# Second attention layer computed transposed, and part of its MLP in three fp32r products, in a graph attention kernel on 8 cores

## The edit

In layer 2 the attention product puts out o with features on the partitions and nodes along the free axis: two products of 128 columns for each graph in place of one of 256. The steps oT and their copies go. o + b2 (b2 now a column) is turned back for every graph by two transposes into the bank in which Y adds the MLP's output, and DVE's addition goes; the normalisation reads PSUM. The scores turn the column f12 with is_transpose, with the mask added behind them. For units 0 and 1 the MLP uses three fp32r products; w1, w2 (fh, fl), o (oh, ol) and the relu output (rh, rl) are split by ACT, DVE and POOL. All four orders and the banks are new, and there are eleven warming products where there were ten.

```diff
-ADDED_BY_PE = 3
+SPLIT_UNITS = 2
-WARM = (10,)
+WARM = (11,)
 PE_ORDER = """
...
-    Nb5 P2_1@0 Na6@4 R2@5 O1@6 Ma0@0 Na7@3 Nb6 P2_2@2 Nb7 oT1@5 R3@1 Mb0@7 R4@6 O2@0 Y0@4 P2_3@2 Mb1@1 P2_4@5 oT2@7
-    O3@6 O4@3 Ma1@0 Ma2@2 Mb2@4 Y1@5 oT3@7 Y2@1 oT4@0 Ma3@6 Mb3@3 Mb4@4 Yi3@2 Yi4@7 Ma4@5 Y3 Y4
...
+    W9@4 G14@5 W10@2 Nb2 G15@0 W11@3 Nb3 P2_0@4 W12@7 O0@5 W13@2 R1@0 Na4@4 W14@3 Na5@6 Nb4 P2_1@7 W15@0 Mb0@5 O1@1
+    Yi0@2 Ma0@7 Nb5 Na6@1 Na7@3 R2@7 Nb6 Nb7 Mb1@0 P2_2@4 R3@7 Ma1@6 R4@5 Y0 O2@0 Yi1@7 P2_3@4 Y1 O3@6 P2_4@5 Ma2@1
+    Mb2@3 O4@4 Yi2@0 Y2 Mb3@2 Ma3@5 Mb4@1 Yi3@3 Y3 Ma4@6 Yi4@4 Y4
 DVE_ORDER = """
...
-    P2e2 oTe1 Rm3 Rm4 On2 Rr3 Rr4 Rp3 Rp4 Ov2 P2e3 Yb0 P2e4 Yst0 On4 Mbe1 Ynb0 Mae1 ob2 Ov3 Ov4 Mbe2 Mae2 Yb1 Yst1
-    Yb2 ob4 Ynb1 Yst2 Yc2 Yst3 Yst4 Yc3 Yc4 Ye2 Ye3 Ye4
...
+    On1 Ov1 Wv14 Nd5 oh1 Wv15 Wl14 ol1 Wl15 Rm2 Nd6 Rr2 Rp2 Nd7 Mbe1 P2e2 Rm3 Rr3 ob1 Rm4 rl1 Rp3 Yst0 Rr4 Rp4 Ov2
+    Ynb0 On3 ob2 Yst1 Ov3 Ynb1 Ov4 Yst2 ob4 Yc2 Yst3 Ye2 Yc3 Yst4 Yc4 Ye3 Ye4
 POOL_ORDER = """
-    LNp0 LNp1 whL0 whL1 LNp2 LNp3 LNp4 Sp0 Hl2 Sp1 woL0 Sp2 whL2 Sp3 woL1 Sp4 Sp5 whL3 Hl3 woL2 Wl0 Wl1 Wl2 Wl4 Sp6
-    Hl4 Wl10 xb4 ob0 Yp0 ob3 Yg0 Yo0 Yp1 Yp2 Yg1 Yo1 Yp3 Yp4
+    LNp0 LNp1 whL0 whL1 LNp2 LNp3 LNp4 Sp0 woL0 Sp1 whL2 Sp2 Sp3 Hl2 whL3 Wl0 Wl1 Sp4 woL3 Wl3 Wl4 Sp6 Wl5 Sp7 Hl4 xb0
+    xb2 fl0 Wl6 Wl7 Wl8 Wl9 ob0 Wl13 xb4 fl1 rl0 Yp0 Yg0 Yp1 ob3 Yo0 Yp2 Yg1 Yp3 Yo1 Yp4
...
                 psum = free_bank(f"R{u}")
-                pe.matmul(psum[:, 0:count * P], ident_b[:], mask[:, 0:count, :].rearrange("p a m -> p (a m)"), start=True, stop=False,
-                          skip_group_check=True)
                 for b in range(count):
                     pe.wait_ge(n_dots, 2 * (first + b) + 2)
-                    mm = pe.matmul(psum[:, b * P:(b + 1) * P], f12[:, first + b, 1:2].to_broadcast([P, P]), ident[:], start=False, stop=(b == count - 1),
-                                   skip_group_check=True)
-                mm.then_inc(r_mm, 1)
+                    pe.matmul(psum[:, b * P:(b + 1) * P], f12[:, first + b, 1:2].to_broadcast([P, P]), ident[:], start=(b == 0),
+                              stop=False, is_transpose=True, skip_group_check=True)
+                pe.matmul(psum[:, 0:count * P], ident_b[:], mask[:, 0:count, :].rearrange("p a m -> p (a m)"), start=False, stop=True,
+                          skip_group_check=True).then_inc(r_mm, 1)
...
-                    mm = pe.matmul(psum[:, b * O2:(b + 1) * O2], in_turn(p2, UNITS2[u])[:, b, :], in_turn(wh2, UNITS2[u])[:, b, :],
-                                   start=True, stop=True)
-                mm.then_inc(o_mm, 1)
-
-            def turn_o(u):
-                pe.wait_ge(o_elu, u + 1)
-                psum = free_bank(f"oT{u}")
-                for b in range(UNITS2[u][1]):
                     for k in range(KO):
                         at = (b * KO + k) * P
-                        mm = pe.transpose(psum[:, at:at + P], o_f(UNITS2[u])[:, b, k * P:(k + 1) * P], ident[:])
-                mm.then_inc(ot_mm, 1)
+                        mm = pe.matmul(psum[:, at:at + P], in_turn(wh2, UNITS2[u])[:, b, k * P:(k + 1) * P],
+                                       in_turn(p2, UNITS2[u])[:, b, :], start=True, stop=True)
+                mm.then_inc(o_mm, 1)
 
             def mlp_in(u, d):
-                wait_step(pe, ot_copied, f"oTe{u}")
...
+                if u < SPLIT_UNITS:
+                    wait_step(pe, o_low, f"ol{u}")
+                    wait_step(pe, ffn_low, "fl0")
+                    _, o_h, o_l = split_o(u)
+                    three(by_graph(free_bank(f"M{'ab'[d]}{u}"), u, P),
+                          [(w1_h[:, k, cols], w1_l[:, k, cols], o_h[:, :, k * P:(k + 1) * P], o_l[:, :, k * P:(k + 1) * P])
+                           for k in range(KO)]).then_inc((ma_mm, mb_mm)[d], 1)
+                    return
+                pe.wait_ge(o_elu, u + 1)
...
                 for b in range(UNITS2[u][1]):
-                    pe.matmul(psum[:, b * O2:(b + 1) * O2], ident[:], y_of(UNITS2[u])[:, b, :], start=True, stop=False,
-                              skip_group_check=True)
+                    for k in range(KO):
+                        at = (b * KO + k) * P
+                        pe.matmul(psum[:, at:at + P], y_of(UNITS2[u])[:, b, k * P:(k + 1) * P], ident[:], start=(b == 0 and k == 0),
+                                  stop=False, is_transpose=True, skip_group_check=True)
 
             def mlp_out(u):
-                added = u >= ADDED_BY_PE
+                psum = bank_of[f"Yi{u}"]
+                first, count = UNITS2[u]
+                if u < SPLIT_UNITS:
+                    wait_step(pe, relu_low, f"rl{u}")
+                    wait_step(pe, ffn_low, "fl1")
+                    _, r_h, r_l = split_relu(u)
+                    for b in range(count):
+                        for k in range(KD):
+                            cols = slice(k * P, (k + 1) * P)
+                            for left, right in ((r_h, w2_h), (r_h, w2_l), (r_l, w2_h)):
+                                mm = pe.matmul(psum[:, b * O2:(b + 1) * O2], left[:, b, cols], right[:, k, :], start=False,
+                                               stop=(k == KD - 1 and left is r_l), skip_group_check=True)
+                    mm.then_inc(y_mm, 1)
+                    return
...
-            def y_sum_of(u):
+            def y_before_norm(u):
+                return by_graph(bank_of[f"Yi{u}"], u, O2)
```

More of the change, by code:

```diff
@@ L45 @@
 """.split()
 ACT_ORDER = """
[L47 to L51, removed]
+    aH0 hTe0 whH0 whH1 whH2 whH3 hTe1 Qe0 Qe2 LNr2 Fh0 woH1 Fh1 hTe2 Su0 LNr3 Fh2 Se0 Su1 Su2 Su3 Se1 Fh3 Se2 Fh4 Se3
@@ L52 @@
+    Hh2 Su4 PTe2 Wn1 We0 PTe3 We1 Se4 Su5 Wh1 Gh5 Su6 Hh3 Gh7 Su7 Se5 Wn2 Wn3 We2 We3 PTe4 Wh2 PTe5 Se6 We4 Wn5 Wh3
+    We5 Wh4 Wn6 We6 Se7 Gh9 Gh10 Wn7 PTe7 fh0 We7 Wh6 Gh11 Gh13 Ru0 Wn9 We8 We9 Re0 Wh8 Nh0 Wn10 Wh9 We10 Gh15 Wn11
+    We11 Wn12 Wh10 We12 Oe0 Nh2 Ru1 Re1 We13 Wn14 Wn15 We14 We15 Wh13 Oe1 Wh14 Mae0 Wh15 Nh4 Ru2 Nh5 fh1 Re2 Mbe0 rh0
+    Ru3 Re3 Mae1 Ru4 rh1 Re4 Nh6 On2 Nh7 Oe2 P2e3 Yn0 Oe3 P2e4 Mae2 Mbe2 On4 Oe4 Yn1 Mbe3 Mae3 Mbe4 Mae4
 """.split()
 DVE_ORDER = """
-    LNs0 LNr0 aL0 LNs1 wa0 wa1 LNr1 wa2 wa3 wa4 wa5 LNs2 wa6 wa7 LNb2 waS0 LNs3 MK0 Fl0 Fl1 LNb3 LNs4 woH0 woH1 Sm0
@@ L55 @@
[L55 to L59, removed]
@@ L60 @@
-    P2e2 oTe1 Rm3 Rm4 On2 Rr3 Rr4 Rp3 Rp4 Ov2 P2e3 Yb0 P2e4 Yst0 On4 Mbe1 Ynb0 Mae1 ob2 Ov3 Ov4 Mbe2 Mae2 Yb1 Yst1
-    Yb2 ob4 Ynb1 Yst2 Yc2 Yst3 Yst4 Yc3 Yc4 Ye2 Ye3 Ye4
+    LNs0 LNr0 aL0 LNs1 wa0 LNr1 wa1 wa2 wa3 wa4 wa5 LNs2 wa6 wa7 LNb2 waS0 MK0 LNs3 Fl0 LNs4 LNb3 woH0 Fl1 Sm0 LNb4
+    woH2 Fl2 LNr4 hTe3 Sr0 Sm1 Sm2 hTe4 Sr1 Fl3 Sm3 PTe0 PTe1 Sr2 Qe1 Qe3 woH3 Sr3 Fl4 Wn0 PTl2 Sm4 Wv0 PTl3 woL1 Wh0
+    Wv1 Gh4 Sr4 Gl4 Gl5 Gh6 Sm5 Gl6 Gl7 woL2 Sr5 Sp5 Sm6 Wv2 Hl3 Wv3 Hh4 Wn4 PTl4 PTl5 Wl2 Sr6 Sm7 Wv4 Wv5 Gh8 Wh5 Gl8
@@ L137, in gat_kernel @@
         b1_col = sb("b1_col", [P, KD])
-        b2_bc, gamma_bc, beta_bc = (sb(f"{t}_bc", [P, O2]) for t in ("b2", "gamma", "beta"))
+        b2_col = sb("b2_col", [P, KO])
+        gamma_bc, beta_bc = (sb(f"{t}_bc", [P, O2]) for t in ("gamma", "beta"))
         x_in = sb("x_in", [P, B, F])
@@ L164, in gat_kernel, with as_matrix @@
         p2 = sb("p2", [P, 2 * GP, P])
+        def as_matrix(t):
+            return t.rearrange("p (k a) n -> p k (a n)", k=KO)
+        w1_h, w1_l = as_matrix(rows[:, 0:H]), as_matrix(rows[:, H:2 * H])
+        w2_h, w2_l = as_matrix(pick_f1[:]), as_matrix(pick_f2[:])
         def flat(ap):
@@ L187, in x_by_chunk @@
             return x_in[:, b, :].rearrange("n (p k) -> n k p", k=KF)
-        def o_f(unit):
-            return graphs(h_f, unit)
         wheads_f = z[:, B - H:B].rearrange("p h a n -> p h (a n)").rearrange("p h (k o) -> p (h k) o", k=KF)
@@ L228, in gat_kernel @@
         p2_mm, o_mm, o_exp_done, o_elu = (sem(t) for t in ("p2_mm", "o_mm", "o_exp_done", "o_elu"))
-        ot_mm, ma_mm, mb_mm = (sem(t) for t in ("ot_mm", "ma_mm", "mb_mm"))
-        y_mm, y_sum, y_stats, y_aggr, y_var, y_rstd, y_nbias, y_norm, y_gamma, y_done, y_centred, y_last = (
-            sem(t) for t in ("y_mm", "y_sum", "y_stats", "y_aggr", "y_var", "y_rstd", "y_nbias", "y_norm", "y_gamma",
+        ma_mm, mb_mm = (sem(t) for t in ("ma_mm", "mb_mm"))
+        y_mm, y_stats, y_aggr, y_var, y_rstd, y_nbias, y_norm, y_gamma, y_done, y_centred, y_last = (
+            sem(t) for t in ("y_mm", "y_stats", "y_aggr", "y_var", "y_rstd", "y_nbias", "y_norm", "y_gamma",
                              "y_done", "y_centred", "y_last"))
@@ L238, in of_each @@
             return {e: sem(f"{name}_by_{e}") for e in engines}
-        ln_relu, ht_copied, q_copied, pt_copied, g_high, w_neg, n_copied, p2_copied, o_neg, ot_copied = (
+        ln_relu, ht_copied, q_copied, pt_copied, g_high, w_neg, n_copied, p2_copied, o_neg = (
             of_each(t, "act", "dve") for t in ("ln_relu", "ht_copied", "q_copied", "pt_copied", "g_high", "w_neg",
```

(104 more changed lines are left out.)

35 lines of the change are left out of this document (12 added, 23 removed).

## The program it belongs to

```python
h = relu(layernorm(x))                      # x: [64, 128, 256], layernorm without gain
# _gat_heads(x, adj, W, a): O = W.shape[-1]
Wh = einsum('bnf,hfo->bhno', x, W)
f1 = einsum('bhno,ho->bhn', Wh, a[:, :O]);  f2 = einsum('bhno,ho->bhn', Wh, a[:, O:])
e = f1[:, :, :, None] + f2[:, :, None, :]
e = where(e > 0, e, 0.01 * e);  e = where(adj[None, None] > 0, e, -1e9)
attn = softmax(e, axis=-1)
gat = einsum('bhnm,bhmo->bhno', attn, Wh)
# layer 1: 4 heads of 256, layer 2: one head
h = elu(gat_heads(h, adj, W_heads, a_heads));  h = transpose(h, (0, 2, 1, 3)).reshape(B, N, -1)
out = elu(gat_heads(h, adj, W_out[None], a_out[None])[:, 0])
ffn = maximum(out @ w1 + b1, 0.0) @ w2 + b2
y = ffn + out
result = x + layernorm(y) * ln_gamma + ln_beta
```

## Baseline

| what | before |
|---|---|
| median of 3 runs | 115.9 us (115.34 to 116.57) |
| the profiled execution's own time | 116.17 us |
| span of its slowest core | 112.9 us by the page, 113.1 us in the answers of the trace |
| spans of the 8 cores | 112.4 to 113.1 us |
| granted TensorE clock, by core | 0.982 to 0.994 |
| PE busy (x697) | 103.4 us, 92% |
| DVE busy (x287) | 100.2 us, 89% |
| ACT busy (x188) | 68.3 us, 61% |
| POOL busy (x48) | 43.2 us, 38% |

### One profiled run, no edit

One profiled execution on the slowest core, in us unless ns is written; L12 is line 12 of the kernel. 1 busy time (PEld: TensorE's weight loads), 2 busy tenths in 40 slices (PEclk: granted clock), 3 DMA queues, 4 the chain that ended last, 5 costly groups with the idle time before them and its releaser, 6 DMA issues.

```text
span 112.9 us, 2172 instructions; the slowest of 8 cores (112.4 to 113.1 us)
## 1 busy us (share of the span) xinstructions
PE 103.4 (92%) x697; PEld 92.6 (82%) x697; DVE 100.2 (89%) x287; ACT 68.3 (61%) x188; POOL 43.2 (38%) x48
## 2 busy tenths in 40 slices
PE   5889899999999999999999999999999999999500
PEld 2368688887987899999999899999999988889300
DVE  5798999999999999999998995889988879979670
ACT  2416289999999995993387554264782474418100
POOL 5112822579999508174000260500000001474940
PEclk9999999999999999999999999999999999999995
DMA  2999995100000000000000000000000000002044
GB/s 68 210 247 325 271 241 161 55 0 3 0 0 0 6 0 0 0 0 6 0 3 0 0 0 6 0 0 0 0 9 0 0 0 0 3 0 93 0 168 111
DMA packets 5406, 5.60 MB, mean 50 GB/s; under 512 B 644, under 2 KB 4740, under 8 KB 5396
## 3 DMA queue, kind: packets, MB, share of 16 engines
q1 hardware_dynamic: 5376, 5.44, 17.5%
q10 hardware_dynamic: 20, 0.03, 0.1%
HBM read 4.42 MB, written 1.05 MB: 48 GB/s over the span
## 4 chain that ended last, share of the span: by engine, by line
PE 77%; DVE 9%; DMA 5%; ACT 3%; SPq 1%; issue 1%; DVEq 0%
PE bank L471 12%; PE bank L465 8%; PE bank L464 8%; PE bank L463 8%; PE bank L587 7%; PE bank L589 7%; PE bank L588 7%; PE bank L655 6%; DMA z<-in_L_gnn_W_heads_dram 5%; PE bank L557 3%; PE bank L618 3%; PE bank L538 2%; PE bank L601 2%; DVE z_shift L894 2%; PE bank L628 2%; DVE ot L879 1%
## 5 line engine op out<-in xcount | busy, mean ns | idle before, releaser
L1102 POOL TENSOR_TENSOR rstd<-ve,half_power 128x2 f32<-128x2 f32 (+1 forms) x10 | 6.9, 693 | 31.4 <-DVE ve L819 31.4
L587 PE MATMUL bank<-wout_h,h_h 128*128 128x256 f32 x64 | 18.8, 293 | 0.0
L589 PE MATMUL bank<-wout_h,h_l 128*128 128x256 f32 x64 | 18.1, 282 | 0.0
L588 PE MATMUL bank<-wout_l,h_h 128*128 128x256 f32 x64 | 18.1, 282 | 0.0
L1137 POOL TENSOR_TENSOR h_l<-elu_out,h_h 128x512 fp32r<-128x512 f32 x5 | 6.6, 1327 | 18.9 <-DVE h_h L1058 12.1
L463 PE MATMUL bank<-g_h,wheads_h 128*128 128x256 f32 x48 | 13.7, 285 | 0.0
L465 PE MATMUL bank<-g_h,wheads_l 128*128 128x256 f32 x48 | 13.6, 283 | 0.0
L464 PE MATMUL bank<-g_l,wheads_h 128*128 128x256 f32 x48 | 13.6, 283 | 0.0
L727 ACT ACTIVATE elu_exp<-elu_exp 128x512 f32<-128x512 f32 x16 | 9.7, 629 | 6.2 <-DVE elu_exp L928 6.1
L702 ACT ACTIVATE z<-z,z_shift 128x128 f32<-128x128 f32 x32 | 12.5, 412 | 0.0
L588 PEld LDWEIGHTS bank<-wout_l,h_h 128*128 128x128 f32 x64 | 12.2, 191 | 0.1
(11 more groups left out here) (137 smaller groups left out, 292.6 us busy)
## 6 DMA issues: line engine op xcount, KB each, us to landing
z<-in_L_gnn_W_heads_dram SPq DMA_DIRECT2D x4, 256.0 KB, 5.8
elu_out<-in_L_gnn_W_out_dram SPq DMA_DIRECT2D x2, 512.0 KB, 9.8
x_in<-in_x_dram SPq DMA_DIRECT2D x3, 256.0 KB, 7.0
out_dram<-z SPq DMA_DIRECT2D x3, 256.0 KB, 2.8
w_f<-in_L_gnn_w_dram SPq DMA_DIRECT2D x2, 256.0 KB, 9.2
x_in<-in_x_dram SPq DMA_DIRECT2D x2, 128.0 KB, 2.4
ao_all<-in_L_gnn_a_out_dram SPq DMA_DIRECT2D x1, 256.0 KB, 10.7
out_dram<-z SPq DMA_DIRECT2D x2, 128.0 KB, 3.1
```

What stands on the lines that cost most here:

```text
L587: pe.matmul(psum, h1_h[:, p % 2, head, o, cols], wo_h[:, k, :], start=(k == 0), stop=False)
L588: pe.matmul(psum, h1_h[:, p % 2, head, o, cols], wo_l[:, k, :], start=False, stop=False)
L589: mm = pe.matmul(psum, h1_l[:, p % 2, head, o, cols], wo_h[:, k, :], start=False, stop=(k == KH - 1))
```

## On the chip

Faster: a run takes 4.0% less time than it did.

| what | after | beside before |
|---|---|---|
| median of the runs | 111.23 us (111.16 to 111.26, 4 runs) | 116.11 us (115.34 to 116.57, 4 runs) |
| ratio to before | 0.9595, interval 0.9546 to 0.9645 | |
| profiled execution's own time, span of its slowest core | 111.25 us, 109.4 us | 116.17 us, 113.1 us |
| PE busy | 100.7 us, 92% | 103.4 us |
| DVE busy | 93.5 us, 85% | 100.2 us |

The kernel is 4.9 us faster in this comparison. Run once more beside before on another chip, the kernel after took 111.41 us against 115.56 us, 4.15 us less.

The account below looks back on a forecast made before the run. PE was taken to set the pace, busy throughout 90 to 100 us. Its terms summed to 2.9 us off PE, with some 0.5 us off the finish and about 0.4 us back: 113.2 us, range 111.5 to 115.6.

Parts of the forecast that it names:

- What bounds the kernel: At 90 to 100 us: PE sets the pace, busy throughout at clock 1.00; DVE, next, is busy for 8.64 us.
- The scores in transpose mode: Layer-2 scores: one of two passes goes in each of eight score products, 0.9 us less on PE.
- The transposed second layer: Layer 2: 16 transposes of o removed, 1.8 us; o + b2 by 16 transposes added, 0.9 us net.
- The three fp32r products in place of plain fp32: MLP of units 0 and 1: 16 products, 6.9 us, become 48 of 0.12 us, 5.8 us; 1.1 us less.
- a rival in which they hurt: Strongest slower case: POOL's low parts come one row ahead of layer 2's projections, 117 us; slower by over 1% 0.10.
- VectorE's work: DVE, whole kernel: loses the additions and copies of oT, gains splits of about the same cost.
- The end: Behind PE's end: one centring and ending fewer on DVE, some 0.5 us; Y4 waiting for ACT's relu gives about 0.4 back.
- GpSimd's low parts: Ahead of layer 2's projections: five more on POOL at 1.33 us; as slower case, PE waits 4 us, time 117.
- The base and the sum: Whole kernel: 2.9 us off PE, some 0.5 us off behind its end, about 0.4 us back; 113.2 us expected.

## Looking back

### Why the prediction was wrong on the size and right on the direction

The main cause of the measured gain is less work on TensorE, which is busy nearly all the time from start to end: in the profiled executions its last product ended 3.3 us earlier, at 102.6 us of the span in place of 105.9, of some 4.1 us by which the kernel became faster (111.41 against 115.56 us side by side; 116.11 against 111.23 us in the first comparison). Behind that product the span became 0.3 us shorter, and some 0.5 us lies outside the spans. The instructions I had priced at 2.9 us less, and with every record taken at the closest spacing of its kind they measure 2.9 us less (94.2 to 91.3 us). What I left out are the new lists, which fix for each engine which steps it takes, in which sequence and with which PSUM banks.

- **What bounds the kernel** I took to be TensorE, by a window near the end in which it is busy throughout at a granted clock of 1.00. That held there. In the first 30 us it was not the whole story: the chain of waits of the kernel before ran over ScalarE and VectorE from 16.5 to 27 us, and both were busy for nearly all of 20 to 30 us.
- **The scores in transpose mode** I took for 0.9 us less. The eight products did take 0.86 us less of TensorE (1.73 to 0.87 us); done alone in the kernel before they gave 0.6 to 0.7 us (114.67 against 115.31 us, ratio 0.9941, interval 0.9916 to 0.9966), which doesn't exclude 0.9. The Trainium skill, in "TensorE: Matmul & The Clock Gate", section Terms, calls the transpose mode four times faster for fp32. The traces here show a factor of two: a plain fp32 product of 128 columns is two records of 0.11 us and a turned one is one of 0.109 us, so the skill's factor would have priced each turn too low by half.
- **The transposed second layer** I took for 1.8 us of transposes less and 0.9 us net more for turning o + b2, 0.9 us less in sum. With the old orders it gave 0.8 us beyond the scores (113.85 against 114.67 us). The term was right in size, although cutting steps out of the old sequence opened new holes in it.
- **The three fp32r products in place of plain fp32** I took for 1.1 us less. Taking them out of the kernel after costs 1.2 to 1.4 us (112.65 us against 111.41 and 111.23), and 0.9 us on TensorE. Right within what the runs can tell: the splitting work cost nothing that shows, and GpSimd is busy for 52.3 us of 109.
- **New lists: the step that failed.** The prediction gave them no price, beyond the finish and a rival in which they hurt. With the operations held fixed, the new lists with one more warming product took 112.65 us where the old ones, with the removed steps cut out, took 113.85: 1.2 us, about as much as the split of the MLP gave. It is the largest of the differences from my terms. Of the 1.2 us, 0.8 us lies in the spans, where TensorE's last product ended 0.8 us earlier too, and 0.4 us outside them. From 20 to 30 us TensorE waited 0.6 us less. A part of the rest is the refilling of holes that the cut sequence had and the kernel before did not, so the 1.2 us is not all a gain over the kernel before. What I could have read from the trace before is that its chain of waits leaves TensorE for 10 us: there TensorE waits for other engines (1.3 us in 20 to 30 us by the starts of its records), and new lists can take a part of that away.
- **VectorE's work** I took to stay about even. It fell from 100.2 to 93.5 us, because the new lists also give steps to other engines: with the operations held fixed, VectorE's busy time fell from 97.2 to 91.4 us, ScalarE's rose from 66.7 to 71.9 and GpSimd's from 42.6 to 48.6. Whether this relief or the new sequence makes the 1.2 us, no run tells.
- **The end.** I took 0.5 us off for a shorter finish of VectorE and gave 0.4 us back for the last product's wait on ScalarE. The wait is there (0.24 us idle ahead of the last products). The finish became shorter by 1.2 us, and was worth nothing: with VectorE's old sequence put back, its end came 1.2 us later and the kernel took 111.32 us, the same. The stores of four units are issued one behind the other as soon as GpSimd's last addition has ended. Spread over 3.11 us they landed 2.2 and 2.4 us behind their issue, and issued within 1.93 us after 3.4 and 3.6 us. The Trainium skill, in "DMA: Bandwidth & Descriptors", section "Anatomy of one DMA — SWDGE (gpsimd) path", gives about 2.0 us as the fixed cost of a transfer that GpSimd issues. The stores here are issued by SyncE, and the spread ones landed near that figure.
- **GpSimd's low parts**, my way to a slower kernel at 117 us, did not hold anything up: it does ten of them in place of five at 1.3 us each, idles for 13.9 us ahead of them, waiting for ScalarE, and no wait of TensorE ends with it.
- **The base and the sum.** The forecast counted from 115.9 us. Its terms add up to 3.0 us, which gives 112.9 us; the 0.3 us up to 113.2 us had no price of its own. The kernel before was at 116.1, 115.3 and 115.6 us in three comparisons, while the kernel after stayed within 111.2 to 111.4. The run's time stood 2.1 to 3.2 us (median about 2.3) above the span of its slowest core in the kernels with the old orders and 1.7 to 1.9 us (median 1.8) in all kernels with the new ones. No run here shows what makes this part; it is some 0.5 us of the gain, and it stays open.

By the runs' times the measured parts are 0.6 (scores), 0.8 (second layer), 1.2 (lists) and 1.2 to 1.4 us (split), near 4 us in sum. Priced were 0.9, 0.9, nothing and 1.1 us. What inside the lists makes the 1.2 us isn't settled. The one trial, two score tiles moved back ahead of the first attention products, made TensorE wait for a PSUM bank and took 117.73 us.

### What to carry to other kernels

When TensorE is the pace, a change can be summed from the spacing of its records in the chain of waits, and that sum held within 0.3 us for each operation here. Sum the waits too: where the chain of the kernel before leaves TensorE, new lists are a term of their own, as large here as any of the operations. Busy time doesn't show it, as overlapping records hide it; the starts of the records do. When two such sums are compared, look at where each begins and ends: 0.6 us of the difference here was a wait that had moved in front of the first product. Before an engine's finish is shortened, look at when the stores are issued: here they waited for another engine and went out in a bunch, and nothing was gained.

### What the runs showed of the hardware

- A plain fp32 matmul is two records, spaced 0.216 us each at 256 columns and 0.11 us each at 128. An fp32 transpose of 128 x 128 is one record, 0.109 us from the next, although the record itself lasts some 0.27 us. One fp32r matmul of 256 columns takes 0.117 to 0.120 us, so that three of them (0.35 us) are cheaper than one fp32 product (0.43 us).
- The same fp32r matmuls came 0.120 us apart (median) in the kernels before and with the scores alone, and 0.117 to 0.118 us apart in the others, at a granted clock of 1.00 in all. These 336 products of the two projections took 41.0 us of TensorE before and 40.3 us after, waits counted in. The kernels with the smaller spacing share the transposed second layer and what belongs to it, and not the orders; why it changes isn't known.
- After a wait of 1.9 us in the middle of the work the granted clock fell to 0.50 (1.2 GHz) about 1 us after TensorE had gone on, and stayed there for more than 3 us. Together, the waits and the lower clock had the first fp32r attention product of layer 1 start at 37.6 us in place of 31.7 (medians of the cores), 5.8 of the 6.3 us that this kernel took more.
